# Second attention: where two projection units, the values product and one small copy stand in each slot

## What was changed

TensorE's order in a slot was scores of the next slot, one unit, transposes, one unit, values. It becomes values of the slot before, scores of the next, transposes, two units. Two units now also stand ahead of the loop, after the scores of slot 0. ScalarE's copies of the units follow that order. On VectorE `copy_out(G - 1)` moves from between the second and third `normalise` of slot G to behind the fourth one, ahead of `mask_scores(G + 1)`.

```diff
             def ahead_units(G):
-
-                third = max(0, left - 2 * 11)
-                n = max(0, min(2 + (G < third), left - 2 * G - min(G, third)))
-                return n - n // 2, n // 2
+                return max(0, min(2, left - 2 * (G + 1)))
...
                 scores(0, 0)
+                ahead.tensor(pe, AHEAD, 4 * ahead_units(-1))
                 for G in range(ALL):
-                    first, second = ahead_units(G)
+                    if G:
+                        values(G - 1)
                     if G + 1 < ALL:
                         scores(*divmod(G + 1, groups))
-                    ahead.tensor(pe, AHEAD, 4 * first)
                     transposes(G)
-                    ahead.tensor(pe, AHEAD, 4 * second)
-                    values(G)
+                    ahead.tensor(pe, AHEAD, 4 * ahead_units(G))
+                values(ALL - 1)
...
+                for r in range(per_ch):
+                    exp(0, r)
+                ahead.scalar(act, AHEAD, ahead_units(-1))
                 for G in range(ALL):
-                    first, second = ahead_units(G)
-                    for r in range(per_ch):
-                        exp(G, r)
-                    ahead.scalar(act, AHEAD, first)
                     copy_probT(G)
-                    ahead.scalar(act, AHEAD, second)
+                    if G + 1 < ALL:
+                        for r in range(per_ch):
+                            exp(G + 1, r)
+                    ahead.scalar(act, AHEAD, ahead_units(G))
...
-                for p in range(B):
+                for G in range(ALL):
+                    p, g = divmod(G, groups)
+                    if G >= 2:
+                        copy_out(G - 2)
                     dve.wait_ge(bias_done, p + 1)
-                    for g in range(groups):
-                        G = groups * p + g
-                        mask_scores(G)
-                        if g == groups - 1 and p < B - 1:
-                            dve.wait_ge(s_done, pairs * (p + 1))
-                            mask_bias(p + 1)
-                        for r in range(per_ch):
-                            normalise(G, r)
-                            if G and r == 1:
-                                copy_out(G - 1)
+                    mask_scores(G)
+                    if g == groups - 1 and p < B - 1:
+                        dve.wait_ge(s_done, pairs * (p + 1))
+                        mask_bias(p + 1)
+                    for r in range(per_ch):
+                        normalise(G, r)
+                copy_out(ALL - 2)
                 copy_out(ALL - 1)
```

## What the kernel has to compute

```python
# second cross attention: 8 batches, 64 queries, 512 keys, 16 heads of 32
q = shape(H @ Wq, Lq) * dph ** (-0.5)
k = shape(T @ Wk, Lkv)
v = shape(T @ Wv, Lkv)
scores = jnp.einsum('bhqd,bhkd->bhqk', q, k)
ext = (1.0 - mask.astype(scores.dtype))[:, None, None, :] * jnp.finfo(scores.dtype).min
scores = scores + ext
attn = jax.nn.softmax(scores.astype(jnp.float32), axis=-1).astype(scores.dtype)
out = jnp.einsum('bhqk,bhkd->bhqd', attn, v)
out = out.transpose(0, 2, 1, 3).reshape(B, Lq, INNER)
return out @ Wo
```

## Where the time went without the edit

| what | value |
|---|---|
| median of 3 runs | 1187.73 us |
| the profiled execution | 1191.02 us, span 1189.2 us |
| PE busy over the span | 1117.5 us (94%) |
| 865 to 913 us (slots with units) | PE busy 46.02 of 48.00 us, clock 1.00 |
| 913 to 972 us (slots with units) | PE busy 56.63 of 59.00 us, clock 1.00 |
| 972 to 1010 us (slots without units) | PE busy 27.04 of 38.00 us, clock 0.82 |
| one reciprocal, one division (VectorE, a row) | 161 ns, 487 ns |
| one `copy_out` (VectorE) | 285 ns |
| wait of `mask_bias` for the mask's load | 32.9 us in all, 7 times |
| mask load, from issue to landing | 5.2 / 8.8 / 10.9 us (min, median, max) |

### Profiler output for the unedited kernel

How to read it: one execution, slowest core, us unless ns; L and a number is a source line. 1 busy time by engine, 2 the same in 40 slices (tenths; PEclk the granted TensorE clock), 3 DMA queues, 4 the chain that set the end, 5 groups by cost and what they waited for, 6 DMA issues and landing times. The chain is left out here.

```text
span 1189.2 us, 18291 instructions
## 1 busy us (share of the span) xinstructions
PE 1117.5 (94%) x7382; PEld 842.9 (71%) x7382; DVE 551.4 (46%) x1134; ACT 469.3 (39%) x888; POOL 249.8 (21%) x237
## 2 busy tenths in 40 slices
PE   7999999999999999998999999998899986798958
PEld 6667777777777777787877887674477764578846
DVE  5012222222224444436464226767245556667687
ACT  4333333354443333431103222754356666145221
POOL 0001111000000000403344650950010000473253
PEclk9999999999999999999999999999999998899979
DMA  8023323142423332507222315440835532220031
GB/s 320 22 91 136 144 89 142 54 162 89 162 89 116 123 112 90 196 27 254 77 80 78 93 51 215 175 149 37 327 127 203 213 134 81 72 70 1 1 98 45
DMA packets 57988, 141.11 MB, mean 119 GB/s; under 512 B 5296, under 2 KB 14640, under 8 KB 53296
## 3 DMA queue, kind: packets, MB, share of 16 engines
q1 hardware_dynamic: 46816, 110.31, 26.9%
q10 hardware_dynamic: 11088, 29.63, 6.7%
HBM read 101.12 MB, written 38.80 MB: 118 GB/s over the span
## 5 line engine op out<-in xcount | busy, mean ns | idle before, releaser
L194 PE MATMUL bank<-ahead_ctx_hi,ahead_w_hi 128*128 128x512 f32 x384 | 160.7, 418 | 10.8 <-DVE ahead_w_lo L794 8.0
L194 PE MATMUL bank<-ahead_ctx_hi,ahead_w_lo 128*128 128x512 f32 x384 | 151.7, 395 | 0.0
L194 PE MATMUL bank<-ahead_ctx_lo,ahead_w_hi 128*128 128x512 f32 x384 | 151.5, 394 | 0.0
L825 DVE CUSTOM_DVE_ANT_0 xa_prob<-bank,xa_bias 128x512 f32<-128x512 f32 x64 | 41.7, 689 | 173.9 <-PE bank L606 164.0
L194 PEld LDWEIGHTS bank<-ahead_ctx_hi,ahead_w_hi 128*128 128x128 f32 x384 | 73.1, 190 | 55.9 <-issue 33.1
L410 ACT ACTIVATE xa_v<-bank 128x512 f32<-128x512 f32 x64 | 38.4, 600 | 174.2 <-PE bank L194 174.2
L194 PE MATMUL bank<-xa_wv_hi,ahead_ctx_hi 128*128 128x512 f32 x256 | 104.5, 408 | 0.0
L194 PE MATMUL bank<-xa_wv_lo,ahead_ctx_hi 128*128 128x512 f32 x256 | 101.2, 395 | 0.0
L194 PE MATMUL bank<-xa_wv_hi,ahead_ctx_lo 128*128 128x512 f32 x256 | 101.0, 394 | 0.0
L281 ACT ACTIVATE ahead_staging<-bank 128x512 f32<-128x512 f32 x64 | 38.1, 595 | 141.9 <-PE bank L194 137.1
L194 PEld LDWEIGHTS bank<-ahead_ctx_hi,ahead_w_lo 128*128 128x128 f32 x384 | 72.8, 190 | 16.0
(11 more groups left out here) (302 smaller groups left out, 2366.6 us busy)
## 6 DMA issues: line engine op xcount, KB each, us to landing
ahead_staging<-in_ff_w SPq DMA_DIRECT2D x32, 512.0 KB, 4.4
ahead_kv_d<-ahead_staging ACTq DMA_DIRECT2D x64, 256.0 KB, 2.0
xa_kv<-ahead_kv_d SPq DMA_DIRECT2D x8, 2048.0 KB, 8.2
xa_ctx_raw<-in_ctxT SPq DMA_DIRECT2D x32, 256.0 KB, 3.4
ahead_ctx_d<-ahead_ctx_hi SPq DMA_DIRECT2D x6, 1024.0 KB, 5.6
ahead_ctx_d<-ahead_ctx_lo SPq DMA_DIRECT2D x6, 1024.0 KB, 7.5
ahead_ctx_hi<-ahead_ctx_d ACTq DMA_DIRECT2D x6, 1024.0 KB, 7.9
ahead_ctx_lo<-ahead_ctx_d ACTq DMA_DIRECT2D x6, 1024.0 KB, 10.8
```

The source lines that it names most:

```text
L194: last = pe.matmul(out, lhsT[i], rhs[j], start=start and n == 0, stop=stop and n == 2)
L825: dve.tensor_tensor_reduce(prob[:, slot, :], core.bank[BS[r]][:, :], bias[:, :], -scale, 3.0e38, ALU.add, ALU.min, neg_max[:, slot:slot + ...
```

## Forecast, written ahead of the run

TensorE was taken to bound slots with units, the exponential-division-copy-transposes chain the last five. Losses 7.6 + 3.1 + 2.6 + 0.3 less gains 0.8 and 1.0 gave 11.8 us, lowered to 10.8: 1198.5 us, between 1191.5 and 1203.5.

## Timing with the edit

The edit cost 2.0% of the run time.

| kernel | median | runs | ratio to before, 95% interval |
|---|---|---|---|
| before | 1187.51 us | 4 (1186.49 to 1188.55) | 1 |
| changed | 1211.11 us | 4 (1208.2 to 1212.3) | 1.0195 (1.0177 to 1.0213) |

The change makes the kernel 23.6 us slower. The profiled execution of the changed kernel has a span of 1210.1 us, 20.9 us more than the one before.

What follows compares the result with a forecast made beforehand.

Steps and rivals of the forecast that it cites:

- the chain that the loss was laid to: Odd slots: late mask load, mask_bias, four divisions, then copy_out; transposes can start about 14.0 us after values, wanted at 12.1.
- the term of 7.6 us: Slots 3, 5, 7 and 9: transposes wait 1.9 us each for copy_out behind the late mask, 7.6 us in all.
- some loads will land earlier: Whole kernel: earlier landing of some loads lowers the summed loss from 11.8 to 10.8 us.
- Slot 11: Slot 11, without a unit: the same chain gives 12.0 us from transposes to transposes instead of 8.9, 3.1 more.
- The last slots: Slots 14 and 15: transposes wait for the last division and copy_out, 2.6 us more; slot 13, held by a mask, 0.3.
- The slot of 7.4 us: Slots 14 and 15: transposes 4.0 us after the first exponential, not 2.58; a slot takes 7.4 us instead of 6.5 and 5.7.
- The gains: Loop start: one more unit ahead starts transposes 0 0.8 us earlier; one entry less into units saves about 0.1 a slot, 1 in all.
- The strongest way to the other side: Masks land 2 us sooner, slots 3 to 11 wait for nothing, some 10 us of losses go: 1185 us; chance of faster 0.10.

## Review

### Why the prediction was wrong

The prediction said 1198.5 us, 10.8 us slower, within 1191.5 to 1203.5. Measured was 1211.1 us. The direction was right, and so was the chain that the loss was laid to; the size was half of what came, because two large loads that meet, and the clock behind the long wait, were not in the sum. Slots are the 16 passes of the loop `for G in range(ALL)`; transposes 4 are those of slot 4. Point by point:

**The main cause** is a chain through VectorE. In the old order one unit stood between the scores and the transposes of a slot, and with the other unit behind them it gave the mask's load and VectorE the time they need. In the new order the transposes follow the scores directly, and `copy_out`, which frees their bank, stands behind all four divisions, which in odd slots stand behind a mask that is loaded behind 2 MB of keys and values. TensorE waited 18.8 us for `copy_out` in the changed kernel, 4.3 us before. With `copy_out` put back between the second and third division the kernel took 1196.6 us, with each mask loaded ahead of the keys and values 1197.2 us: either alone returns some 14 of the 23.6 us. The two overlap in part: both of them, together with one context load moved a slot later (5.0 us alone), returned 27 us. The masks loaded first in the old kernel gave 1187.1 us against 1189.3, a ratio of 0.9994 (0.9975 to 1.0013), so by that interval at most some 3 of the late mask's 14 us were already there in the old order.

**The step that failed** is the term of 7.6 us, "1.9 us in slots 3, 5, 7 and 9", which took slot 3 to be like the others. With two slots that are each 0.1 us shorter it gives 1.7 us for transposes 2 to 4, and 9.5 came. Slots 5, 7 and 9 waited 1.80, 1.64 and 1.95 us, as said. But transposes 2 to 4 took 29.82 us instead of 20.33, 9.5 us more. The sum took it that loads land as soon after their issue as before, and took off another 1.0 us because "some loads will land earlier". They landed later: with units done a slot earlier, ScalarE asked for 2 MB of context at 881.64 us, and SyncE for 2 MB of keys and values at 882.39. The latter landed 13.9 us after their issue, not 8.2. The scores of slot 4 waited 4.16 us for them and ran at the half clock, the transposes waited 2.27 us more and ran at the half clock too. With the context load alone issued one slot later, keys and values took 8.9 us, transposes 2 to 4 took 23.55 us, and the kernel took 1206.1 us, 5.0 less. The 1.5 us by which these 23.55 us are still over the forecast lie behind a wait of 1.84 us, where half of the transposes took 1.57 us instead of 1.12 and the units behind them were slower too. By the Trainium skill, DMA: Bandwidth & Descriptors, section "Issuing engines are not separate DMA queues", loads started by different engines run on the same 16 DMA engines and interleave; the trace agrees: separately the load took 8.2 to 8.9 us, together 13.9.

**Slot 11**, forecast 3.1 us more, was 3.3 more (12.24 instead of 8.93 us). Inside it the scores waited 3.44 us for keys and values, which I had not named; they hid in the wait for the mask behind them. With the masks loaded first that wait stayed at 3.72 us and the slot still took 10.0 us, 1.1 more than in the kernel before. The chain that was forecast explains only what lies above that, 2.2 us, so that the number came out is in part luck.

**The last slots**, forecast 2.9 us more in all (2.6 for slots 14 and 15, 0.3 for slot 13), were 4.2 more. Moving `copy_out` behind the fourth division, alone, in the old kernel (1197.7 us, where the kernel before took 1188.1) showed the same: transposes 11 to the last values product took 36.9 us instead of 33.1, 3.8 more. The slot of 7.4 us that was forecast came out at 8.1 for slot 13 to 14 (1008.72 to 1016.77) and 7.0 for slot 14 to 15: the transposes of slots 11, 13 and 15 ran wholly or partly at the half clock behind their long waits (3.81, 3.54 and 3.80 us for 16 of them, where 2.5 us is usual). In the kernel before those of slot 15 did too (3.60 us), and those of slots 11 and 13 in their second half (1.94 and 1.67 us instead of 1.12). For slot 12 nothing was forecast, and it took 0.5 us more to its transposes.

**Behind the loop** nothing was forecast. The profiled executions differ by 1.6 us there, and by 2.6 us with the copy moved alone. The granted clock in a stretch 20 to 40 us behind the last values product was 0.70 in the changed kernel and 0.84 before. The new order does not bring this by itself: with the context load one slot later and all else as in the changed kernel, the part behind the loop took 180.4 us at 0.86, and with the masks loaded first 180.6 us at 0.75. Why single executions differ there stays open. Ahead of the loop, where all these kernels do the same, the first scores start anywhere from 854.65 to 858.07 us, so 1.6 us in one pair of profiles is no loss that is shown.

**The gains** were undersized: transposes 2 started 2.3 us earlier in the span, although the loop began 0.8 us later (first scores at 855.43 instead of 854.65). The forecast was 0.8 plus 0.1 a slot. The 2.79 us of wait went entirely, and with TensorE busy from the first scores on, the stretch from 855 to 883 us had the full clock (1.00); in the kernel before, the clock behind that wait, from 858.5 to 865.2 us, was 0.55. From the first scores to transposes 0 it took 7.76 us instead of 10.58. With `copy_out` put back, the masks loaded first and the context load one slot later, the new order took 1184.3 us against 1189.3 of the old, 5.0 less.

**The strongest way to the other side**, masks that land 2 us sooner, went the other way: they landed later (14.7 us at most, 10.9 before). With each mask loaded ahead of the keys and values its condition was met: the waits of slots 3 to 9 went, and 13.9 us with them, where some 10 were said. Even so the kernel took 1197.2 us and not 1185, since the collision of the loads and the late `copy_out` of the last slots stayed.

### What to carry to other kernels

Work that stands between two dependent steps on the busiest engine is slack for every other engine's chain. Before it is moved, list what ends inside that slack, in each kind of slot, the rare ones too (here every second slot has a mask, and one has a context load). Where an engine reaches a point earlier, ask which loads that point triggers, and what is in flight then: here 2 MB that met another 2 MB, worth 5.0 us. When a bank is freed by a small copy on an engine that works in order, put the copy ahead of the work on that engine that can come later: here behind two divisions instead of four, worth 14.5 us.

### What was not expected of the hardware

- Two loads of 2 MB, asked for within 0.8 us by two engines, lengthened each other: keys and values from 8.2 to 13.9 us, the second context half from 8.1 to 14.0 us. The first context half was not lengthened (6.1 and 6.2 us). With 2 MB of other traffic the price was 5 to 6 us.
- Waits of the same length did not always have the same price. Waits of 1.64 to 1.95 us in slots 5, 7 and 9 of the changed kernel left the clock at 1.00; with the context load one slot later, waits of 1.80 and 1.84 us were followed by transposes at the half clock (1.94 and 1.57 instead of 1.12 us), and by 8.1 instead of 6.5 us up to the next values product. The Trainium skill, TensorE: Matmul & The Clock Gate, section "HAM oscillation — how this bites in real kernels", says that waits for a load between short runs of matmuls bring the clock down again and again. The trace agrees where TensorE waited 4.16 and 2.27 us in a row: the clock from 883 to 913 us was 0.83.
